# One sampling stretch, statistics of two groups on ScalarE, and a new order in the tail of a fused recurrent kernel

**Profiler page.** One profiled execution on the slowest core, in us unless ns is written; L12 is line 12 of the kernel. 1 busy time (PEld: TensorE's weight loads), 2 busy tenths in 40 slices (PEclk: granted clock), 3 DMA queues, 4 the chain that ended last, 5 costly groups with the idle time before them and its releaser, 6 DMA issues.

```text
span 189.4 us, 18751 instructions
## 1 busy us (share of the span) xinstructions
PE 171.3 (90%) x8065; PEld 119.8 (63%) x8065; DVE 146.7 (77%) x791; ACT 130.7 (69%) x581; POOL 130.2 (69%) x342
## 2 busy tenths in 40 slices
PE   7755999999999999999999999999999989998820
PEld 6434776676667776677667676766667756655610
DVE  2743888888888888888888888888888875227995
ACT  5442778887788887888888788877878889433310
POOL 3532567878888888888888788877767771625483
PEclk9999999999999999999999999999999999999985
DMA  5901304130002000200200020006400000000014
GB/s 145 362 12 61 116 0 147 64 111 0 0 3 111 0 0 19 95 0 2 82 30 0 2 112 0 0 3 206 126 2 0 0 2 5 2 3 0 0 55 166
DMA packets 5080, 9.69 MB, mean 51 GB/s; under 512 B 1080, under 2 KB 3136, under 8 KB 5056
## 3 DMA queue, kind: packets, MB, share of 16 engines
q1 hardware_dynamic: 4048, 8.76, 13.4%
q10 hardware_dynamic: 1008, 0.68, 1.2%
HBM read 8.36 MB, written 1.08 MB: 50 GB/s over the span
## 4 chain that ended last, share of the span: by engine, by line
PE 64%; DVE 19%; issue 6%; ACT 3%; POOL 3%; DMA 3%; SPq 1%; DVEq 0%; POOLq 0%
PE p_x L508 21%; PE p_x L500 18%; PE p_gru L526 9%; PE p_gru L520 8%; DVE p_x L928 5%; PE p_x L621 3%; DMA wih<-in_w_ih_dram 3%; DVE q L936 2%; ACT t_full L378 2%; DVE p_x L912 2%; DVE base L915 2%; PE p_x L535 2%; PE p_gru L515 2%; DVE p_x L930 1%; PE p_gru L650 1%
## 5 line engine op out<-in xcount | busy, mean ns | idle before, releaser
L508 PEld LDWEIGHTS p_x<-t_full,coup 128*32 128x32 f32 x4096 | 46.4, 111 | 29.4 <-ACT t_full L378 28.2
L508 PE MATMUL p_x<-t_full,coup 128*32 128x32 f32 x4096 | 59.8, 198 | 2.1 <-issue 1.1
L378 ACT ACTIVATE t_full<-p_x 128x64 f32<-128x64 f32 x127 | 28.5, 224 | 28.5 <-DVE p_x L928 23.7
L500 PE MATMUL p_x<-z,onto 128*32 128x64 f32 x1024 | 42.4, 229 | 2.3 <-issue 1.3
L500 PE MATMUL p_x<-q,onto 128*32 128x64 f32 x1536 | 42.2, 219 | 0.0
L520 PE MATMUL p_gru<-wih,x 128*32 128x192 f32 x528 | 36.0, 329 | 2.7 <-issue 1.5
L526 PE MATMUL p_gru<-whh,hT 128*32 128x192 f32 x528 | 35.9, 333 | 0.3 <-DVE hT L978 0.3
L333 ACT ACTIVATE dist<-ixb,kon 128x256 f32<-128x256 f32 x64 | 31.9, 501 | 0.1
L500 PEld LDWEIGHTS p_x<-q,onto 128*32 128x32 f32 x1536 | 31.7, 110 | 0.0
L928 DVE SCALAR_TENSOR_TENSOR p_x<-p_x,g 128x64 f32<-128x64 f32 x96 | 21.5, 224 | 9.5 <-PE p_x L508 5.1
L500 PEld LDWEIGHTS p_x<-z,onto 128*32 128x32 f32 x1024 | 23.9, 108 | 7.2 <-issue 2.8
(11 more groups left out here) (111 smaller groups left out, 298.3 us busy)
## 6 DMA issues: line engine op xcount, KB each, us to landing
ixb<-grid_scratch SPq DMA_DIRECT2D x8, 512.0 KB, 3.7
wih<-in_w_ih_dram SPq DMA_DIRECT2D x1, 768.0 KB, 5.5
whh<-in_w_hh_dram SPq DMA_DIRECT2D x1, 768.0 KB, 7.0
out_dram<-drv SPq DMA_DIRECT2D x4, 128.0 KB, 1.7
out_dram<-drv ACTq DMA_DIRECT2D x4, 128.0 KB, 1.7
xT<-in_x_dram SPq DMA_DIRECT2D x1, 448.0 KB, 4.1
coup<-in_coup_t_dram SPq DMA_DIRECT2D x1, 256.0 KB, 3.3
xT<-in_x_dram SPq DMA_DIRECT2D x1, 256.0 KB, 3.0
```

The costliest lines, as they stand in the source:

```text
L378: nc.scalar.activation(t_full[:, :], src, ACT.Tanh).then_inc(t_ready, 1)
L500: nc.tensor.matmul(bank[s][32 * j:32 * j + 32, :], onto[:, ONTO.index((s, k)), 32 * j:32 * j + 32], source, start=first, stop=False, skip_ ...
L508: ins = nc.tensor.matmul(bank[s][32 * j:32 * j + 32, 32 * rnn:32 * rnn + 32], coup[:, rm, P * rnn + 32 * j:P * rnn + 32 * j + 32], t_full[ ...
```

**Timings so far.**

| | us |
|---|---|
| median of 3 runs | 191.8 (191.59 to 191.99) |
| profiled execution, its own time | 191.21 |
| its span | 189.4 |
| VectorE busy over the span | 146.7 |
| ScalarE busy | 130.7 |
| GpSimd busy | 130.2 |
| TensorE (PE) busy | 171.3 |

**Task.**

```python
x = x + L0(cond, cond, x, coupling, bias)     # 32 steps of an RK4 oscillator, tanh(q) @ coupling.T four times in each
x = x + L1(cond, x, W_ih, W_hh, b_ih, b_hh)   # GRU over 32 steps, state 256
x = x + L2(x, cond)                           # linear interpolation of each row at grid positions from cond
x = x + L3(x, cond, ...)                      # below; B, S, H = 32, 32, 256

def L3(inputs, ...):
    block_repr = inputs.reshape(B, 8, 4, H).sum(axis=2)
    keys = jnp.einsum('bnh,kh->bnk', block_repr, Wk)
    keys = keys / jnp.sqrt(jnp.mean(keys * keys, axis=-1, keepdims=True) + EPS) * rms_weight
    attn = jax.nn.softmax(jnp.einsum('bnh,h->bn', keys, cond[1]), axis=-1)
    attended = jnp.einsum('bn,bnh->bh', attn, block_repr)
    x = inputs + (attended @ Wo.T)[:, None, :]
    mu, var = mean and variance of x over the last axis
    return (x - mu) / jnp.sqrt(var + EPS) * ln_gamma + ln_beta
```

**Patch.**

- The groups lie otherwise in the banks: 0 and 2, 1 and 3, 4 and 6, 5 and 7 share one, so each half has two banks of its own. A group waits for its bank partner's copy.
- Six groups are sampled ahead of the first block sums, and the order on TensorE behind them is new. Both values go behind the second keys, into other banks; four warming products are gone.
- The epsilon of the key's mean square is added by GpSimd.
- Groups 0 and 2 get their mean and variance from ScalarE (`pair_sums`) and GpSimd (`pair_deviation`). ScalarE normalises three groups (0, 2, 1) and not four. VectorE takes the statistics of six groups and centres and finishes five (3, 4, 6, 5, 7), centring in place in PSUM; `finish` reads PSUM. GpSimd scales and adds for groups 0, 2 and 1.
- The attended products signal in pairs; the second half's no longer wait for reads of the first half.
- The stores go in another order and from other queues.

The core of the diff:

```diff
@@ -249,6 +252,17 @@
             queue.wait_ge(hat_ready, (b + 1) * R)
             diag = hat[:, b * R * N:(b + 1) * R * N].rearrange("p (r q n) -> p (r q) n", r=R, n=P)[:, 0:R * R:R + 1, :]
             return engine.tensor_tensor(diag, diag, ident.rearrange("p (o n) -> p o n", o=1).broadcast_to([P, R, P]), ALU.add)
+        value_psum = (p_x[:, N:2 * N], p_gru[0][:, N:2 * N])
+        ORDER = (0, 2, 1, 3, 4, 6, 5, 7)
+        def group(g):
+            return p_x3[:, 2 * (g // 4) + g % 2, g % 4 // 2, :]
+        def group_rows(g, j):
+            return p_x3[32 * j:32 * j + 32, 2 * (g // 4) + g % 2, g % 4 // 2, :]
         block = ctx.enter_context(nc.Block())
@@ -287,12 +301,9 @@
             sp.dma_start(qvb[:, :], cond[1, :].partition_broadcast(P)).then_inc(ld_att, 16)
-            for g in (0, 1, 4, 5):
-                if g < 2:
-                    sp.wait_ge(y_pool, g + 1)
-                else:
-                    sp.wait_ge(y_dve, g + 1)
+            for g, done, count in ((3, y_dve, 1), (0, y_pool, 1), (2, y_pool, 2), (1, y_pool, 3)):
+                sp.wait_ge(done, count)
                 sp.dma_start(out[4 * g:4 * g + 4, :, :].rearrange("b t n -> (b t) n"), yout[:, g, :]).then_inc(stored, 16)
             sp.wait_ge(stored, 16 * TILES)
@@ -442,7 +453,7 @@
             def sampled(g):
                 act.wait_ge(x3_psum, g + 1)
-                nc.scalar.copy(x3[:, g, :], p_x3[:, g % 4, g // 4, :]).then_inc(x3_act, 1)
+                nc.scalar.copy(x3[:, g, :], group(g)).then_inc(x3_act, 1)
             def keys(h):
                 act.wait_ge(blkT_psum, h + 1)
@@ -453,19 +464,35 @@
                 act.wait_ge(key_psum, h + 1)
                 nc.scalar.activation(junk[:, h, 0, :], p_gru[h][:, 0:N], ACT.Square, scale=N ** -0.5,
                                      accum_out=ss[:, h:h + 1]).then_inc(ss_ready, 1)
+            def value(h):
                 act.wait_ge(val_psum, h + 1)
-                nc.scalar.copy(val[:, h, :], p_gru[1 - h][:, N:2 * N]).then_inc(val_ready, 1)
+                nc.scalar.copy(val[:, h, :], value_psum[h]).then_inc(val_ready, 1)
             def exps(h):
                 act.wait_ge(soft_step, SOFT * h + 3)
                 nc.scalar.activation(soft[:, h, 2, :], soft[:, h, 1, :], ACT.Exp).then_inc(exp_ready, 1)
-            def norms(m):
-                act.wait_ge(nbias_ready, m // 2 + 1)
-                for g in (2 * m, 2 * m + 1):
-                    nc.scalar.activation(nrm[:, g, :], p_x3[:, g % 4, g // 4, :], ACT.Identity, bias=nbias[:, g:g + 1],
-                                         scale=rstd[:, g:g + 1]).then_inc(nrm_act, 1)
+            def pair_sums():
+                act.wait_ge(y_psum, 1)
+                for n in range(2):
+                    nc.scalar.activation(nrm[:, ORDER[n], :], group(ORDER[n]), ACT.Identity, accum_out=pair[:, n:n + 1]).then_inc(pair_sum, 1)
+                act.wait_ge(pair_sum, 2)
+                nc.scalar.activation(pair[:, 2:4], pair[:, 0:2], ACT.Copy, scale=-1.0 / N).then_inc(pair_mean, 1)
+                act.wait_ge(pair_mean, 1)
+                for n in range(2):
+                    nc.scalar.activation(nrm[:, ORDER[n], :], group(ORDER[n]), ACT.Square, bias=pair[:, n + 2:n + 3],
+                                         accum_out=pair[:, n + 4:n + 5]).then_inc(pair_sq, 1)
+            def norm(n):
+                if n < 2:
+                    act.wait_ge(pair_ready, 1)
+                else:
+                    act.wait_ge(nbias_ready, 1)
+                nc.scalar.activation(nrm[:, ORDER[n], :], group(ORDER[n]), ACT.Identity, bias=nbias[:, n:n + 1],
+                                     scale=rstd[:, n:n + 1]).then_inc(nrm_act, 1)
             def block_sums(h):
                 act.wait_ge(blk_psum, h + 1)
@@ -475,19 +502,23 @@
             sampled(2)
             sampled(4)
             block_sums(0)
+            sampled(6)
             keys(0)
             squares(0)
-            sampled(6)
             block_sums(1)
+            keys(1)
             exps(0)
-            keys(1)
             squares(1)
+            value(0)
+            value(1)
             exps(1)
-            norms(0)
-            norms(2)
-            for n, g in enumerate((2, 3, 6, 7)):
-                act.wait_ge(y_dve, n + 1)
+            pair_sums()
+            norm(0)
+            norm(1)
+            norm(2)
+            for n, g in ((2, 4), (3, 6), (4, 5), (5, 7)):
+                act.wait_ge(y_dve, n)
                 act.dma_start(out[4 * g:4 * g + 4, :, :].rearrange("b t n -> (b t) n"), yout[:, g, :]).then_inc(stored, 16)
@@ -612,15 +643,15 @@
                     pe.wait_ge(mix_pool, 4 * g + 4)
                 else:
                     pe.wait_ge(mix_dve, PEEL + 1)
-                if g >= 4:
-                    pe.wait_ge(x3_dve if g % 2 else x3_act, (g - 4) // 2 + 1)
+                if g % 4 >= 2:
+                    pe.wait_ge(x3_dve if g % 2 else x3_act, g // 2)
                 for r in range(R):
                     for j in range(J):
                         b = 4 * g + j
-                        ins = nc.tensor.matmul(p_x3[32 * j:32 * j + 32, g % 4, g // 4, :], x2[:, r, b, :],
+                        ins = nc.tensor.matmul(group_rows(g, j), x2[:, r, b, :],
                                                hat[:, (b * R + r) * N:(b * R + r + 1) * N],
-                                               start=(r == 0 and g < 4), stop=(r == R - 1), skip_group_check=True)
+                                               start=(r == 0 and g % 4 < 2), stop=(r == R - 1), skip_group_check=True)
                 ins.then_inc(x3_psum, 1)
             def block_sums(h):
@@ -644,8 +675,6 @@
             def keys(h):
                 pe.wait_ge(blkT_ready, h + 1)
-                if h == 1:
-                    pe.wait_ge(val_ready, 1)
                 for c in range(2):
                     ins = nc.tensor.matmul(p_gru[h][:, 0:N], blkT[:, h, c, :], wkT[:, c, :], start=(c == 0), stop=(c == 1),
                                            skip_group_check=True)
@@ -656,42 +685,38 @@
                 if h == 1:
                     pe.wait_ge(sc_ready, 1)
                 for c in range(2):
-                    ins = nc.tensor.matmul(p_gru[1 - h][:, N:2 * N], blkT[:, h, c, :], woT[:, c, :], start=(c == 0), stop=(c == 1),
+                    ins = nc.tensor.matmul(value_psum[h], blkT[:, h, c, :], woT[:, c, :], start=(c == 0), stop=(c == 1),
                                            skip_group_check=True)
                 ins.then_inc(val_psum, 1)
             def attend(h):
                 pe.wait_ge(val_ready, h + 1)
-                for g in range(4):
-                    if g % 2 == 0:
-                        pe.wait_ge(attw_ready, 2 * h + g // 2 + 1)
-                    if h == 1:
-                        pe.wait_ge(nrm_act if g < 2 else nrm_dve, g % 2 + 1)
-                    nc.tensor.matmul(p_x3[:, g, h, :], attw[:, h, P * g:P * g + P], val[:, h, :], start=False, stop=True,
-                                     skip_group_check=True).then_inc(y_psum, 1)
+                pe.wait_ge(attw_ready, 2 * h + 2)
+                for m in range(2):
+                    for g in (4 * h + m, 4 * h + m + 2):
+                        ins = nc.tensor.matmul(group(g), attw[:, h, P * (g % 4):P * (g % 4) + P], val[:, h, :], start=False, stop=True,
+                                               skip_group_check=True)
+                    ins.then_inc(y_psum, 1)
             keep_warm(p_x3[:, 3, 0, :], 24)
             pe.wait_ge(ld_kon, 16)
             pe.wait_ge(x2_ready, T - 1)
             pe.wait_ge(x2_last, 1)
-            for g in range(5):
+            for g in range(6):
                 sample(g)
             block_sums(0)
-            sample(5)
+            sample(6)
             turn(0)
-            sample(6)
+            sample(7)
             keys(0)
-            values(0)
-            sample(7)
             block_sums(1)
             turn(1)
-            keep_warm(p_x[:, 0:N], 4)
             keys(1)
+            values(0)
+            values(1)
             attend(0)
-            values(1)
             keep_warm(p_l0[:, 0:N], 12)
             attend(1)
@@ -847,45 +872,52 @@
                 pool.wait_ge(x3_dve if g % 2 else x3_act, g // 2 + 1)
                 nc.gpsimd.tensor_tensor(x3b[:, g, :], x3[:, g, :], bet[:, :], ALU.add).then_inc(x3b_ready, 1)
+            def scaled(n, count):
+                pool.wait_ge(nrm_act, count)
+                nc.gpsimd.tensor_tensor(nrm[:, ORDER[n], :], nrm[:, ORDER[n], :], gam[:, :], ALU.mult).then_inc(gam_pool, 1)
+            def plus_shifted(n, count):
+                pool.wait_ge(gam_pool, count)
+                nc.gpsimd.tensor_tensor(yout[:, ORDER[n], :], nrm[:, ORDER[n], :], x3b[:, ORDER[n], :], ALU.add).then_inc(y_pool, 1)
             def key_rms(h):
+                pool.wait_ge(ss_ready, h + 1)
```

(125 more changed lines are left out.)

**Outcome.** The edit saved 0.51% of the run time.

The changed kernel takes 190.85 us (median of 20 runs, 190.37 to 191.28) against 191.81 us for the kernel before (20 runs). The ratio is 0.9949, 95% interval 0.9935 to 0.9964: 0.5% faster, about 1 us. The profiled execution took 190.57 us, with a span of 188.8 us.

A forecast was written before the change was run, and what follows sets the result against it. In the last 25 us no engine is full; VectorE, nearly never idle after the second half's products, sets the end. Earlier weights (1.7 us) are mostly given back: last pass 186.9 against 187.1, 0.2 less contention; 191.4 us, range 190.4 to 192.4.

The forecast's parts named there:

- the end of the last pass: VectorE's last finishing pass in the tail: predicted to end at 186.9 us against 187.1 before.
- less contention with GpSimd: VectorE's finishes in the tail: a little less contention with GpSimd could add 0.2 us of gain.
- The front: Work up to the second softmax: second weights near 177.2 us instead of 178.9, second products ending near 180.3 instead of 181.95.
- The giving back: Tail: ScalarE's sums and GpSimd's steps delay a power to near 180.2 us, stalling VectorE about 0.6 us.
- The step that missed: Behind VectorE's last statistics: ten centring and finishing passes of 0.43 to 0.47 us each, 4.5 us, ending at 186.9.
- The other side: Tail: finishes overlapping GpSimd's additions take 0.93 us each, end 1.5 us later, 193.0 us; slower by over 0.2% had chance 0.24.

**Why the prediction was right, and which of its terms were off.**

**The main cause.** The gain needs two parts of the change at once. The new order up to the second softmax brings the second weights 2.0 us earlier (16.50 us after the first sampling product instead of 18.50). The new banks let the second half's products use them at once, so these end 2.8 us earlier (18.70 instead of 21.51). With the old order put back into the changed kernel, it took 192.97 us beside 191.45 for the kernel before on the same chip. With everything, and only a wait of the second products on the normalising of groups 0 and 2 put in, it took 192.76 us beside 191.53. The whole took 190.85 us against 191.81. The new order alone, put into the kernel before, took 192.77 us beside 191.45, and 192.02 beside 191.53 with TensorE kept busy; there the first half's statistics also came later, and ScalarE began to normalise at 18.76 instead of 17.80, so a part of that loss need not come from the banks.

Two further parts are smaller in the traces. With the statistics of groups 0 and 2 back on VectorE instead of ScalarE the second products started as early, but the end came 0.65 us later. With the centred groups put back into SBUF it came 0.24 us later.

Of the 2.8 us, 0.76 are left at the end. The last variance comes 1.23 us earlier (22.02 instead of 23.25), and behind it stand ten passes in 3.90 us, where the kernel before had six in 3.43.

**The time.** 191.4 us was forecast, 190.4 to 192.4, with faster as the likeliest side (chance 0.47); 190.85 was measured. The direction and the order of the waits were right, and the gain came out at 0.96 us instead of 0.4. Of that 0.4 only 0.2 came from the end of the last pass (186.9 against 187.1). The other 0.2 was for less contention with GpSimd, but the passes had already been counted without contention.

**The front.** The forecast had the second weights at 177.2 us, 1.7 earlier, and the second products' end near 180.3. They came at 177.06 and 179.26. The products' end was mis-sized by 1.0 us: the two halves' values, of 1.03 us each, overlapped and started 0.87 us apart, and the first attended products started at 174.33 and not near 175.0 (172.9 for the second keys and twice 1.03), so the warming products and the second products behind them started earlier as well. By the rows this was worth little at the end: VectorE then waited for the power, and took up its statistics of the second half again only at 180.19. No run tests this.

**The giving back.** The forecast said that ScalarE's sums and GpSimd's steps behind them would keep VectorE waiting about 0.6 us. It waited 0.74 us, and the chain that ended last runs through these sums. With the old order in the changed kernel the sums started 2.25 us later and the end came 2.26 us later; the second weights moved by 2.26 as well, so it is the chain and the wait of 0.74 us, not that run, that name the sums. The sums are still the better choice: with the statistics of the two groups back on VectorE, the end came 0.65 us later and the kernel took 191.41 us. The last variance ended near where the forecast had it (182.4 forecast, 182.58 measured), but by two misses that cancel. The sums began at 175.41 and not at 176.0, and the power that VectorE waited for was done at 179.51 and not near 180.2. From there to the last variance the work took 3.07 us and not 2.2; the shift in it, recorded with 0.66 us, stood in no term that the forecast named.

**The step that missed.** Ten passes of centring and finishing were counted at 0.43 to 0.47 us each, 4.5 us together. From the last variance's end at 182.58 to the last pass's end at 186.48 they took 3.90 us, 0.39 each. The recorded 0.47 us of one pass overlaps the next pass. The kernel before already showed it: three statistics in a row took 1.08 us, where one alone took 0.42.

```profile
177.07 0.42 DVE L1102 BATCH_NORM_STATS2 st<-p_x 128x6 f32<-128x256 f32 x1
...
181.02 1.08 DVE L1102 BATCH_NORM_STATS2 st<-p_x 128x6 f32<-128x256 f32 x3
```

That term is off by 0.6 us, about the difference between the forecast gain and the measured one.

**The other side.** The forecast feared 193.0 us if the finishes beside GpSimd's additions took 0.93 us each, as two did in the kernel before. Those two stood beside GpSimd's multiplications by gamma, and not beside additions. Here a finish took 0.47 with one of its inputs in PSUM. With both inputs in SBUF it took 0.55, and GpSimd's three additions 2.75 us instead of 2.09; the end came 0.24 us later and the kernel took 191.25 us. The Trainium skill, "GPSIMD Engine Reference", section "1. Specifications", says that GpSimd shares its SBUF interfaces with VectorE and that instructions of VectorE with two SBUF inputs contend. This case's traces agree (GpSimd's additions of 0.70 us became 0.92), and they give the place of the centred groups 0.24 us of the 0.76 in the tails. By the ratios it is about 0.7 us, with intervals that just touch, so how large this part is stays open. Where 0.93 comes from, when 0.55 was measured with centring passes between the finishes, was not tried; in the kernel before the two stood back to back. It matters for the gain: at the 0.39 us of the changed kernel's passes these two would take about 0.8 us and not 1.86 (an estimate from the two traces). So the kernel before might be made faster there without the new order; no run shows it.

**What stays open.** The profiled tails differ by 0.76 us and the medians by 0.96; the interval of the ratio covers both. The run with the wait put in took 1.23 us more than the kernel before on the same chip, where its tail and its median span are 0.65 us longer; why the time outside the spans differs is not known. Which piece of the new order brings the weights forward (values, sampling groups, warming products, epsilon) was not taken apart, and no run had the new order alone with the first half's statistics kept early.

**What to carry to other kernels.**

A reordering that brings a result earlier pays only where its consumer is free at that time: look for what else releases the consumer, above all reads that hold its PSUM bank, and change both together. To judge a change of several parts, put each part back alone; here taking either of the two main parts out costs more than the whole gain. In a row of like passes, take the distance between their starts from the trace, not the recorded duration of one.

**What the runs showed of the hardware.**

- TensorE's clock: behind an idle stretch of 2.51 us, after a long busy one, the granted clock, 1.00 (2.4 GHz) until then, stood at 0.50 (1.2 GHz) through the next products, and eight of them took 3.65 us; with warming products in that stretch it stayed at 1.00 and they took 1.97 us. Waits of 0.79 and 0.80 us in the kernel before left it at 1.00. The Trainium skill, "TensorE: Matmul & The Clock Gate", section "Part 1: The HAM clock gate", says that the clock is gated by how busy the engine has been; these rows agree. The cost at the end of the kernel was 1.0 us of the 1.7 us by which the products were longer.
- Passes of 256 columns on VectorE that alternate between centring in place in PSUM and finishing from PSUM start 0.39 us apart, whether or not GpSimd adds in SBUF beside them; with both inputs of the finish in SBUF, a centring and a finish together take 0.86 us instead of 0.78 beside GpSimd.
- The time at which the same recurrences end varied by up to 1.0 us between profiled executions. ScalarE's second tanh of the recurrence started between 6.90 and 8.31 us, but the kernel that was first there (the changed one) was not the first at the tail (the kernel before), so the spread arises in more than one place.
